# A 98-row stacked slot projection in the attention of a macaron block (FFN, attention, FFN)

**Profile.** One profiled execution on the slowest core, in us unless ns is written; L12 is line 12 of the kernel. 1 busy time (PEld: TensorE's weight loads), 2 busy tenths in 40 slices (PEclk: granted clock), 3 DMA queues, 4 the chain that ended last, 5 costly groups with the idle time before them and its releaser, 6 DMA issues.

```text
span 535.4 us, 12227 instructions
## 1 busy us (share of the span) xinstructions
PE 470.2 (88%) x3847; PEld 311.4 (58%) x3847; DVE 447.8 (84%) x1155; ACT 298.4 (56%) x651; POOL 171.4 (32%) x199
## 2 busy tenths in 40 slices
PE   1778899999999668889989989985789999999996
PEld 0344566666666445766766766764455666666664
DVE  3699999999999837897888888876598999999997
ACT  3544555555555665657656656643555555555552
POOL 2999950000000373555556555534000000000000
PEclk9999999999999898999999999996599999999999
DMA  6222000000000000000000000000000000000002
GB/s 202 89 61 81 1 0 0 0 0 0 0 1 1 1 1 0 2 1 1 0 0 0 0 0 0 0 1 1 2 1 2 0 0 0 0 0 0 0 0 78
DMA packets 6693, 7.04 MB, mean 13 GB/s; under 512 B 784, under 2 KB 5136, under 8 KB 6672
## 3 DMA queue, kind: packets, MB, share of 16 engines
q1 hardware_dynamic: 6528, 6.39, 3.8%
q10 hardware_dynamic: 144, 0.39, 0.2%
HBM read 5.73 MB, written 1.05 MB: 13 GB/s over the span
## 4 chain that ended last, share of the span: by engine, by line
PE 61%; DVE 19%; issue 10%; ACT 4%; POOL 3%; DMA 1%; DVEq 0%; POOLq 0%; ACTq 0%
PE bank L1106 15%; PE bank L1118 9%; PE bank L1120 9%; PE bank L1119 9%; DVE h L773 4%; PE bank L1283 4%; DVE q_heads L859 3%; PE bank L1155 2%; DVE h_lo L779 2%; ACT gate_s L300 2%; PE bank L1231 2%; PE bank L1157 2%; PE bank L1156 2%; DVE x L762 2%; DVE stats L671 1%
## 5 line engine op out<-in xcount | busy, mean ns | idle before, releaser
L305 ACT ACTIVATE h_hi<-h 128x512 f16<-128x512 f32 x144 | 90.7, 630 | 135.4 <-DVE h L773 135.4
L773 DVE SCALAR_TENSOR_TENSOR h<-bank,gate_s 128x512 f32<-128x512 f32 x144 | 99.4, 690 | 27.2 <-ACT gate_s L300 21.7
L1106 PE MATMUL bank<-w_hi,h_hi 128*128 (+1 forms) x576 | 105.8, 220 | 15.7 <-DVE h_lo L779 10.9
L1118 PE MATMUL bank<-xt_hi,w_hi 128*128 128x512 f16 x288 | 110.7, 385 | 0.1
L1119 PE MATMUL bank<-xt_hi,w_lo 128*128 128x512 f16 x288 | 110.7, 384 | 0.0
L1120 PE MATMUL bank<-xt_lo,w_hi 128*128 128x512 f16 x288 | 110.7, 384 | 0.0
L1106 PE MATMUL bank<-w_hi,h_lo 128*128 (+1 forms) x576 | 105.0, 220 | 0.0
L1106 PE MATMUL bank<-w_lo,h_hi 128*128 (+1 forms) x576 | 105.0, 219 | 0.0
L779 DVE TENSOR_TENSOR h_lo<-h,h_hi 128x512 f16<-128x512 f32 x144 | 103.4, 718 | 0.1
L762 DVE SCALAR_TENSOR_TENSOR x<-bank,wts,x 128x128 f32<-128x128 f32 x288 | 86.4, 343 | 1.3 <-PE bank L1106 0.9
L300 ACT ACTIVATE gate_s<-bank 128x512 f32<-128x512 f32 x144 | 83.6, 581 | 0.0
(11 more groups left out here) (170 smaller groups left out, 881.6 us busy)
## 6 DMA issues: line engine op xcount, KB each, us to landing
wf<-in_w_ffn SPq DMA_DIRECT2D x8, 384.0 KB, 3.0
x<-in_x SPq DMA_DIRECT2D x4, 256.0 KB, 5.2
out_dram<-x SPq DMA_DIRECT2D x4, 256.0 KB, 2.3
cst<-in_consts SPq DMA_DIRECT2D x1, 454.0 KB, 5.6
wf<-in_w_ffn ACTq DMA_DIRECT2D x1, 384.0 KB, 4.5
wqkvg<-in_w_qkvg SPq DMA_DIRECT2D x1, 256.0 KB, 3.2
wslots<-in_w_slots SPq DMA_DIRECT2D x1, 256.0 KB, 3.1
wo<-in_w_out SPq DMA_DIRECT2D x1, 64.0 KB, 2.9
```

Of the source, the lines that this page charges most:

```text
L305: act.activation(h_hi[:, g, ih, :], h32[:, ih, :], ACT.Copy).then_inc(hhi_done, 1)
L773: nc.vector.scalar_tensor_tensor(h32[:, ih, :], up_ps[ih][:, :], HS / (XS * WS), gate_s[:, ih, :], ALU.mult, ALU.mult).then_inc(hmul_done, 1)
L1106: i = mm(dst, hp[:, g, ih, c * P:(c + 1) * P], wcols(wp, e, at, D), start=(k == 0), stop=(k == 3 * IH - 1))
L1118: mm(ps[:, :], wcols(w_hi, e, at, P), xt_hi[:, ts], start=True, stop=False)
```

**Timings so far.**

- median of 3 runs (lowest, highest): 538.96 us (538.45, 539.47)
- span of the profiled execution, first to last instruction: 535.4 us
- median less span, what lies around it: 3.56 us
- PE, DVE, ACT, POOL busy over the span: 470.2, 447.8, 298.4, 171.4 us
- granted TensorE clock, mean of the span: 0.971
- one slot projection pass, records in 200 to 340 us: 397 ns each, 14 of each of the three terms
- last of the attention weight loads issued by SP; POOL's first work on them: 41.48 us; 58.24 us

**Task.**

```python
sk = jnp.clip(x @ sk_w1 @ sk_w2 + sk_b2, -CLAMP, CLAMP)
sv = jnp.clip(x @ sv_w1 @ sv_w2 + sv_b2, -CLAMP, CLAMP)
wk = jnp.exp(sk); zk = jnp.cumsum(wk, axis=2)
S = jnp.where(mask, einsum('bhtd,bhsd->bhts', q, k), 0.0)
logits = einsum('bhts,bhsm->bhtm', S, wk) * scale / zk
p = softmax(logits)
wv = jnp.exp(sv); zv = jnp.cumsum(wv, axis=2)
A = jnp.where(mask, einsum('bhtm,bhsm->bhts', p / zv, wv), 0.0)
o = einsum('bhts,bhsd->bhtd', A, v)
```

**Change tried.** The three terms are put below one another along the contraction, so that one pass makes them: 32 rows of high low-rank values times high weights, 32 of high values times low weights, 32 of low values times high weights, and two rows of ones times the high and the low part of the bias, 98 rows together.

To have the low-rank values three times below one another, the weights of the low-rank projection are repeated three times in columns (96 instead of 32), ACT copies 96 rows of its result in the new `low_st`, and DVE subtracts in place on rows 64 to 95 alone. SP loads the 32 slot weight rows three times and the bias row twice (5 DMAs instead of 1, behind the other attention weights). POOL makes the stacked weights `wslots_st` with two new constant columns that choose the high or the low part by row; `low_hi` and `low_lo` are no longer zeroed, and rows 96 to 127 of `low_st` are set to one.

```diff
-        low_hi = sb("low_hi", [P, T], F16)
-        low_lo = sb("low_lo", [P, T], F16)
+        low_st = sb("low_st", [P, T], F16)
...
-            split(wlow_hi[:, :], wlow_lo[:, :], wlow[:, :], wsc[:, 0:2 * LOW], E - 1)
+            split(wlow_hi[:, :, :], wlow_lo[:, :, :], wlow[:, :].unsqueeze(1).broadcast_to([P, 3, 2 * LOW]),
+                  wsc[:, 0:6 * LOW].rearrange("p (b r) -> p b r", b=3), E - 1)
...
-            split(wslots_hi[:, :], wslots_lo[:, :], wslots[:, :], wsc[:, 0:2 * HM], E + 1)
-            for zeros in (low_hi[:, :], low_lo[:, :], state[:, :, :], zero16[:, :]):
-                nc.gpsimd.memset(zeros, 0.0)
+            def stack_slots():
+                rows = slice(0, SLOT_ROWS)
+                pool.wait_ge(wlo_done, E + 1)
+                nc.gpsimd.tensor_scalar(wsc[rows, 0:2 * HM], wslots[rows, :], WS, None, ALU.mult).then_inc(wscaled, 1)
+                pool.wait_ge(wscaled, E + 2)
+                nc.gpsimd.tensor_copy(wslots_hi[rows, :], wsc[rows, 0:2 * HM]).then_inc(whi_done, 1)
+                pool.wait_ge(whi_done, E + 2)
+                nc.gpsimd.tensor_scalar(wslots[rows, :], wslots_hi[rows, :], cst[rows, C_PART:C_PART + 1], None, ALU.mult)
+                nc.gpsimd.tensor_scalar(wsc[rows, 0:2 * HM], wsc[rows, 0:2 * HM], cst[rows, C_LOW:C_LOW + 1], None,
+                                        ALU.mult).then_inc(wscaled, 1)
+                pool.wait_ge(wscaled, E + 3)
+                nc.gpsimd.tensor_tensor(wslots_st[rows, :], wsc[rows, 0:2 * HM], wslots[rows, :], ALU.add).then_inc(wlo_done, 1)
+            nc.gpsimd.memset(low_st[6 * LOW:P, :], 1.0).then_inc(ones_set, 1)
...
-                nc.vector.scalar_tensor_tensor(low_lo[0:2 * LOW, g * GW:(g + 1) * GW], low_ps[g % 2], 1.0 / (XS * WS),
-                                               low_hi[0:2 * LOW, g * GW:(g + 1) * GW], ALU.mult,
+                rows = slice(4 * LOW, 6 * LOW)
+                nc.vector.scalar_tensor_tensor(low_st[rows, g * GW:(g + 1) * GW], low_ps[g % 2][rows, :], 1.0 / (XS * WS),
+                                               low_st[rows, g * GW:(g + 1) * GW], ALU.mult,
...
-                three(slots_ps[:, :], (low_hi[:, bass.ds(c * P, P)], low_lo[:, bass.ds(c * P, P)]),
-                      (wslots_hi[:, :], wslots_lo[:, :]), S["slots_done"])
+                mm(slots_ps[:, :], low_st[0:SLOT_ROWS, bass.ds(c * P, P)], wslots_st[0:SLOT_ROWS, :], start=True,
+                   stop=True).then_inc(S["slots_done"], 1)
```

More of the change, by code:

```diff
@@ L42 @@
 CLAMP = 32.0
+SLOT_ROWS = 6 * LOW + 2
 XS = 64.0
@@ L53 @@
 C_REST = C_TRI + P
-C_HEAD = C_REST + P
+C_LOW = C_REST + P
+C_PART = C_LOW + 1
+C_HEAD = C_PART + 1
 C_IOTA = C_HEAD + H
@@ L72, in constants @@
     out[:, C_REST:C_REST + P] = row[:, None] > row[None, :]
+    out[:, C_LOW] = (row // (2 * LOW) == 1) | (row == 6 * LOW + 1)
+    out[:, C_PART] = 1 - 2 * out[:, C_LOW]
     out[:, C_HEAD:C_HEAD + H] = row[:, None] // DK == np.arange(H)[None, :]
@@ L106, in macaron_kernel @@
         wqkvg_lo = sb("wqkvg_lo", [P, 4 * D], F16)
-        wlow_hi = sb("wlow_hi", [P, 2 * LOW], F16)
-        wlow_lo = sb("wlow_lo", [P, 2 * LOW], F16)
+        wlow_hi = sb("wlow_hi", [P, 3, 2 * LOW], F16)
+        wlow_lo = sb("wlow_lo", [P, 3, 2 * LOW], F16)
         wslots_hi = sb("wslots_hi", [P, 2 * HM], F16)
-        wslots_lo = sb("wslots_lo", [P, 2 * HM], F16)
+        wslots_st = sb("wslots_st", [P, 2 * HM], F16)
         tri16 = sb("tri16", [P, P], BF16)
@@ L195, in macaron_kernel @@
         router_ps = bank[5][:, 0:NC * ER]
-        low_ps, v_ps, g_ps = [b[0:2 * LOW, :] for b in bank[0:2]], bank[2:4], bank[4:6]
+        low_ps, v_ps, g_ps = [b[0:6 * LOW, :] for b in bank[0:2]], bank[2:4], bank[4:6]
         state_ps, sum_ps, qk_ps, slots_ps, s_ps, c_ps, vturn_ps, oturn_ps = bank
@@ L250, in _ @@
                 sp.dma_start(wf[:, e % WF, :], w_ffn[e]).then_inc(experts_loaded[e], 16)
-            for dst, src in ((wqkvg, w_qkvg), (wlow, w_low), (wslots, w_slots), (wo, w_out), (gn, gnorm)):
+            for dst, src in ((wqkvg, w_qkvg), (wlow, w_low), (wo, w_out), (gn, gnorm)):
                 sp.dma_start(dst[:, :], src).then_inc(attn_loaded, 16)
+            for b in range(3):
+                sp.dma_start(wslots[b * 2 * LOW:(b + 1) * 2 * LOW, :], w_slots[0:2 * LOW, :]).then_inc(attn_loaded, 16)
+            for b in range(2):
+                sp.dma_start(wslots[6 * LOW + b:6 * LOW + b + 1, :], w_slots[2 * LOW:2 * LOW + 1, :]).then_inc(attn_loaded, 16)
             for g in range(NG):
@@ L327, in prepare @@
                     act.wait_ge(ones_set, 2)
-                act.activation(low_hi[0:2 * LOW, g * GW:(g + 1) * GW], low_ps[g % 2], ACT.Copy,
+                act.activation(low_st[0:6 * LOW, g * GW:(g + 1) * GW], low_ps[g % 2], ACT.Copy,
                                scale=1.0 / (XS * WS)).then_inc(S["low_hi_done"], 1)
@@ L562, in split @@
                 nc.gpsimd.tensor_tensor(lo, scaled, hi, ALU.subtract).then_inc(wlo_done, 1)
-            pool.wait_ge(attn_loaded, 80)
-            split(wlow_hi[:, :], wlow_lo[:, :], wlow[:, :], wsc[:, 0:2 * LOW], E - 1)
+            pool.wait_ge(attn_loaded, 16 * 9)
+            split(wlow_hi[:, :, :], wlow_lo[:, :, :], wlow[:, :].unsqueeze(1).broadcast_to([P, 3, 2 * LOW]),
+                  wsc[:, 0:6 * LOW].rearrange("p (b r) -> p b r", b=3), E - 1)
             split(wqkvg_hi[:, :], wqkvg_lo[:, :], wqkvg[:, :], wsc[:, 0:4 * D], E)
-            split(wslots_hi[:, :], wslots_lo[:, :], wslots[:, :], wsc[:, 0:2 * HM], E + 1)
-            for zeros in (low_hi[:, :], low_lo[:, :], state[:, :, :], zero16[:, :]):
+            def stack_slots():
[10 more added lines that the diff above has]
+                nc.gpsimd.tensor_tensor(wslots_st[rows, :], wsc[rows, 0:2 * HM], wslots[rows, :], ALU.add).then_inc(wlo_done, 1)
+            pool.wait_ge(consts_loaded, 16)
+            stack_slots()
+            pool.wait_ge(wlo_done, E + 2)
+            nc.gpsimd.memset(low_st[6 * LOW:P, :], 1.0).then_inc(ones_set, 1)
+            pool.wait_ge(ones_set, 1)
+            for zeros in (state[:, :, :], zero16[:, :]):
                 nc.gpsimd.memset(zeros, 0.0)
-            pool.wait_ge(consts_loaded, 16)
             nc.gpsimd.tensor_copy(tri16[:, :], tri)
@@ L576, in _ @@
             nc.gpsimd.tensor_copy(head16[:, :, :], cst[:, C_HEAD:C_HEAD + H].unsqueeze(2).broadcast_to([P, H, P])).then_inc(ones_set, 1)
-            pool.wait_ge(ones_set, 1)
-            nc.gpsimd.memset(low_hi[2 * LOW:2 * LOW + 1, :], 1.0).then_inc(ones_set, 1)
             pool.wait_ge(ones_set, 2)
@@ L1167, in prepare @@
                     pe.wait_ge(S["low_lo_done"], g - 1)
-                three(low_ps[g % 2], (wlow_hi[:, :], wlow_lo[:, :]), (xt_hi[:, ts], xt_lo[:, ts]), S["low_turned"])
+                three(low_ps[g % 2], (wlow_hi[:, :, :], wlow_lo[:, :, :]), (xt_hi[:, ts], xt_lo[:, ts]), S["low_turned"])
                 for ps, at, done, read in ((v_ps[g % 2], 2 * D, "v_projected", "v_copied"), (g_ps[g % 2], 3 * D, "g_projected", "gate_silu")):
```

**After the run.** New time over old: 0.994, so faster.

The changed kernel took 535.03 us (median of 6, 534.29 to 537.25) against 538.71 (6, 538.34 to 539.81) for the kernel before beside it: ratio 0.994 (0.9921 to 0.9959). In another series it was 535.54 (9) against 538.36 (27): 0.9943 (0.9922 to 0.9963). Forecast were 536.7 and a range of 535.0 to 538.6, so the time came out at the range's lower end, 0.03 inside it. The profiled execution took 534.29 us, its span is 532.3.

A forecast was written before the change was run, and what follows sets the result against it. Attention was taken as bound by PE and DVE, both nearly full, with slots and norm_apply reaching turn_o almost together. -0.87 - 1.84 + 1.02 - 0.6 = -2.29 from 538.96 gave 536.7 us, range 535.0 to 538.6.

The forecast's parts named there:

- Steady steps: Attention steps 4 to 15: norm_apply still holds turn_o, so each step gains 0.05 us, not 0.43; -0.6 us.
- Step 1: Attention step 1, no turn_o yet, PE at 1.2 GHz: two passes of 0.43 to 0.44 on the path; -0.87 us.
- Step 2: Attention step 2: passes give 0.43, and DVE's slot_inv starts ahead of POOL's slot_r, giving 1.41 more; -1.84 us.
- step 3: Attention step 3: gives part back, pz waits for POOL's slots_low and the step lasts 11.04 us; +1.02 us.
- A: Rival: no exchange in step 2, slot_r still sets the end of q_heads; -1.6, 537.4 us, chance 0.15.
- D: Rival: POOL first in every step, all from step 3 of the 10.38 kind; +1.5, 540.5 us, chance 0.08.
- C: Rival: chain of waits taken at its word, two passes gained in each of 15 steps; 7.3, 531.7 us, chance 0.05.
- B: Rival: hidden, step 1 meets another late wait (ACT's queue), steady 0.05 lost; -0.4, 538.6 us, chance 0.12.
- First FFN: POOL's changed weight work beside the FFN: 0, or -0.5 if TENSOR_TENSOR misses h_lo, +0.5 if an operation collides.
- E: Rival: port rule to the letter, h_lo waits for both added scalings, two more 0.50 stalls; 537.7 us, chance 0.07.
- `prepare`: Low-rank projection with 96 weight columns for 32: no effect, same 512 moving columns and PE hides the load.
- The carried 3.56: The 3.56 us between the profiled span of 535.4 and the median, carried over unchanged into the forecast.

The follow-up runs named there:

- busy_after: Changed kernel with idle passes on PE where it stands still outside the steady steps; 533.57 us (10 runs).
- busy_pad: Changed kernel with the idle passes of busy_after, plus two idle passes behind each slot projection; 535.45 us (9 runs).
- busy_before: Kernel before with idle passes on PE where it stands still outside the steady steps; 539.0 us (12 runs).
- before_five: Kernel before with two more idle passes in each slot projection, five instead of three; 543.26 us (6 runs), ratio 1.0081.
- undisturbed pair: warm_before and warm_after, which differ by the change and have no low granted clock between 50 us and the drain; 535.23 and 533.27 us.
- first pair: First traces of the kernel before and the changed kernel, without added idle passes; spans 535.4 and 532.3 us.
- warm_one: warm_before with only the first of the three slot passes, the two correction terms left out; 533.81 us (6 runs), ratio 0.9921.
- warm_before: Kernel before with idle passes where PE stands still outside the steady steps and idle transposes in the first 21 us; 535.23 us, ratio 0.9932.
- warm_after: Changed kernel with the same idle passes and transposes as warm_before; 533.27 us (6 runs), ratio 0.9912.
- warm pair: warm_before and warm_after, the kernel before and the changed kernel with the same idle work; 535.23 and 533.27 us.
- pad_all: Changed kernel with its one slot pass followed by two idle ones, three passes again; 536.01 us (10 runs), ratio 0.9933.
- warm kernels: warm_before, warm_after, warm_one, and warm_after with norm_apply behind the first rope multiplication; 535.23, 533.27, 533.81 and 531.15 us.

**Why the prediction was right, and where it was short.**

- **Steady steps, -0.6: right in sum, by some luck.** In the steady steps `norm_apply` is what `turn_o` waits for, as said, but it gives 0.06 in odd steps, as forecast, and nothing in even ones; the sum is met because step 4 gives 0.23 (10.26 - 10.03 + 6 x 0.06 = 0.59). That 0.23 goes with POOL being first in step 3, as it is in busy_after and busy_pad and is not in busy_before, and busy_pad has it with three passes. What was missed: in a step where POOL is first, `slot_inv` ends behind `slot_r` whenever DVE comes, and before_five shows the same from the other side.
- **Step 1, -0.87: right at the low clock, where it was read** (-0.74), and nothing at the high one. The rows said that the clock was low; that this is an accident of the execution they did not say.
- **Step 2, -1.84, and step 3, +1.02: right.** -1.75 and +0.86 in the undisturbed pair, by the exchange forecast. The first pair has -1.47, with PE at the low clock into step 2.
- **Rivals.** A falls with step 2 (`slot_inv` 0.69), D with the even kinds unchanged. C falls with the 148.66 of warm_one: 1.45 for 30 passes, not 0.43 a step. B was half right: step 1 does meet ACT's queue at the high clock; its total of -0.4 is refuted by steps 2 and 3.
- **First FFN, 0 (-0.5 to +0.5): size off.** -0.72 without the low clock, outside the stated bounds. The lower bound's reason was right: the TENSOR_TENSOR missed `h_lo`, and PE's stall (0.50, in warm_before 0.33) went. The gain is not there in every execution: in busy_before, whose FFN took the later course, `h_lo` came 0.04 ahead of the slot weights' TENSOR_TENSOR and took 0.68, without a stall behind it. E falls. By the Trainium skill (page "SBUF — State Buffer", section "Who interferes with whom") a VectorE instruction with two SBUF inputs contends with a GpSimd instruction that reads SBUF. The traces agree for a TENSOR_TENSOR (`h_lo` 2.11 for 0.68) and only in part for a TENSOR_SCALAR: 0.68 beside both of 1.56 in the kernel after, 0.82 and 0.96 beside those of 1.49 in the kernel before.
- **`prepare`, nothing: wrong, -0.85.** The step that failed is "PE hides the load". It counted moving columns, which are the same, and looked for a cost of 96 columns; the cost was in the 32 columns before, by the spacing of the passes. In the first pair it was hidden: the changed kernel had the low clock at the first low-rank product (181 to 184 us), and took 16.84 from the end of the FFN to the last rest of the low-rank values, where warm_after takes 15.47 (before and warm_before 16.19 and 16.20).
- **The carried 3.56: wrong.** Time less span is 2.0 to 2.1 in the runs since, for both kernels (534.29 - 532.3). If that holds for the profiled execution of before, it took about 537.5, 1.5 less than the median. Taking the gain off the median, as the prediction did, needs no such term; only the span of 533.1 and the time of 536.7 do not belong together.

Sum of the three stages: -0.72 - 0.85 - 1.46 = -3.0, where -2.3 was forecast; the medians gave -3.7, -2.8 and, in the warm pair, -2.0. The -3.0 compares one trace of each kernel. The traces show two things that differ between executions of one kernel, where the clock was low and which course the first FFN took; that they make the whole distance between these figures is not shown.

**What to carry to other kernels.**

Two engines that reach the next instruction together hide work that is taken away and show work that is added: look for what ends last behind the thing removed, in each kind of step apart. When executions differ by as much as the effect, compare stages of the traces, fill the idle places so that the clock stays alike, and do one part of the change alone. Narrow weights among full ones cost PE about 0.1 us at each change here, so repeating columns to fill the array may pay by itself; no run here did that alone.

**What was not expected of the hardware.**

- A change between 128-column and 32-column weights costs about 0.1 us each way on PE; between 128 and 96 columns nothing is seen (0.06 and 0.21, a pass's own spacing).
- 0.01 to 0.02 us at one meeting of DVE and POOL go with the other kind in all steps behind it, 0.64 us in all.
- In the first FFN the passes start 0.43 apart, as they do elsewhere in rows at the 1.2 GHz level, until 23.9 to 26.9 us, while the granted clock reads 1.00. Windows of pad_all, and PE's rows in them:

```profile
24.00:26.00 2.00, 2.00 (x6) 0.74 (x5) 1.65 (x17) 1.11 (x2) 1.84 (x2) 1.00 0.56 187
```
```profile
24.41 0.63 PE L1146 MATMUL bank<-xt_lo,w_hi 128*128 128x512 f16 x1
24.84 0.63 PE L1144 MATMUL bank<-xt_hi,w_hi 128*128 128x512 f16 x1
```

The end of this stretch differs from execution to execution, and the meeting at 28 us follows it: in the eleven traces where it came by 26.2 DVE's `h_lo` is first, in the three where it came at 26.5 to 26.9 POOL's `w_lo` is. The idle f32 transposes of the warm kernels, from 6.6 to 20.7 us, did not end it sooner (23.9 to 26.2); with idle f16 passes in step 0 the clock stayed at 2.4 GHz there in each of the seven traces that have them, and without them it fell for 4 to 14 us in each of the other seven.
